# The causal mask of a chunked scan: a product into the scores and a Relu ahead of the exponential, in place of a masking matmul

## What was changed

The block of zeros and -1e30 and its matmul are left out. The mask is now a 128x128 block of ones and zeros, multiplied into `cbm` by the instruction that copied `cbm` out of PSUM. Since the logs above the diagonal are now unmasked and positive, ScalarE first writes Relu(-log) from PSUM into `dec`, and then takes exp(-that) in place; the second waits for the first by a semaphore. The PSUM bank is free for the next logs after the Relu (`l_held`), no longer after the exponential.

```diff
@@ set-up (mamba_steps_phase)
-                dve.tensor_copy(m.mask[:, :], mask[:, :])
-                dve.tensor_copy(m.ident_bf[:, :], g.ident[:, :])
@@ ACT, exps
-                        act.activation(dec[:, 4 * q:4 * q + 4, :], ps_l[n % 2][:, :]
-                                       .rearrange("p (h n) -> p h n", h=4), ACT.Exp).then_inc(l_exp, 1)
+                        part = dec[:, 4 * q:4 * q + 4, :]
+                        act.activation(part, ps_l[n % 2][:, :].rearrange("p (h n) -> p h n", h=4), ACT.Relu,
+                                       scale=-1.0).then_inc(l_held, 1)
+                        act.wait_ge(l_held, upto(i, NL, u, n + 1))
+                        act.activation(part, part, ACT.Exp, scale=-1.0).then_inc(l_exp, 1)
@@ DVE, take_cb
-                        dve.tensor_copy(cbm[:, :], ps_r[R_OF["cb"][n]][:, 0:CHUNK]).then_inc(cbm_done, 1)
+                        dve.tensor_tensor(cbm[:, :], ps_r[R_OF["cb"][n]][:, 0:CHUNK], m.mask[:, :], ALU.mult)\
+                           .then_inc(cbm_done, 1)
@@ PE, logs
-                        pe.matmul(bank[:, :], m.cs_l[:, :], m.cs_r[:, q * 512:(q + 1) * 512], start=True, stop=False)
-                        pe.matmul(bank[:, :], m.ident_bf[:, :], m.mask[:, :], start=False, stop=True)\
+                        pe.matmul(bank[:, :], m.cs_l[:, :], m.cs_r[:, q * 512:(q + 1) * 512], start=True, stop=True)\
                           .then_inc(l_done, 1)
@@ PE, exp_took
-                            pe.wait_ge(l_exp, upto(i, NL, u, k + 1))
+                            pe.wait_ge(l_held, upto(i, NL, u, k + 1))
@@ constants
-        "c_mask": np.tile(np.where(row <= col, 0.0, -BIG).astype(np.float32), (1, 4)),
+        "c_mask": (row <= col).astype(np.float32),
```

More of the change, by code:

```diff
@@ L1134 @@
 NPAR_K = 3
-BIG = 1e30
 def mamba_steps_phase(nc, g, m, c_neg_a, c_tri, c_after, c_sel_r, c_sel_l, c_mask, w_dt, dt_bias):
@@ L1147, in mamba_steps_phase @@
         tri = p.sb("tri", [P, CHUNK])
-        mask = p.sb("mask", [P, 4 * CHUNK])
         after_tri = p.sb("after_tri", [P, CHUNK])
@@ L1195, in _ @@
                 for dst, src in ((neg_a, c_neg_a), (tri, c_tri), (after_tri, c_after), (sel_r, c_sel_r),
-                                 (sel_l, c_sel_l), (mask, c_mask)):
+                                 (sel_l, c_sel_l), (m.mask, c_mask)):
                     sp.dma_start(dst[:, :], src).then_inc(loaded, 16)
@@ L1367, in mamba_groups_phase @@
         l_done = s("l_done")
+        l_held = s("l_held")
         l_exp = s("l_exp")
@@ L1715, in row @@
                     tap(b + 1, 9); silu(b + 1, 8); x_times_d(b + 1, 6)
-                for sem in (w_hi_done, tap_done, silu_done, xg_done, gate_done, btok_done, l_exp, hi_done, sq_done):
+                for sem in (w_hi_done, tap_done, silu_done, xg_done, gate_done, btok_done, l_held, l_exp, hi_done, sq_done):
                     act.sem_inc(sem, LEAD)
@@ L2080, in mamba_phase @@
             cs_l = p.sb("cs_l", [SEL_ROWS, CHUNK], BF16)
-            mask = p.sb("mask", [P, 4 * CHUNK], BF16)
-            ident_bf = p.sb("ident_bf", [P, P], BF16)
+            mask = p.sb("mask", [P, CHUNK])
         mamba_steps_phase(nc, g, Shared, c_neg_a, c_tri, c_after, c_sel_r, c_sel_l, c_mask, w_in[0], dt_bias)
```

## What the kernel has to compute

```
dA   = dt * A                         # dt > 0, A < 0
cs   = cumsum(dA, over the chunk)     # so cs falls along the chunk
seg  = cs[l] - cs[s]
Lmat = where(s <= l, exp(seg), 0)
scores = (C @ B^T) * Lmat
Ydiag  = scores @ (x * dt)
states = (B * decay)^T @ (x * dt)
Yoff   = (C @ state) * exp(cs)
Y      = Ydiag + Yoff + x * D
out    = norm(Y * silu(gate)) @ w_out
```

## Baseline

| what | value |
|---|---|
| median of the runs | 3154.11 us |
| the profiled execution's own time | 3145.39 us |
| its span | 3143.6 us |
| TensorE (PE) busy | 2820.9 us, 90% of the span |
| VectorE (DVE) busy | 1882.6 us, 60% |
| ScalarE (ACT) busy | 1477.7 us, 47% |
| GpSimd (POOL) busy | 1062.1 us, 34% |
| mean granted TensorE clock | 0.948 |
| `exps`, L1685, ACT | x256, 145.2 us; with x64 table loads of 1283 ns |
| `take_cb`, L1773, DVE | x64, 291 ns median |

### Profiler output for the unedited kernel

How to read it: one execution, slowest core, us unless ns; L and a number is a source line. 1 busy time by engine, 2 the same in 40 slices (tenths; PEclk the granted TensorE clock), 3 DMA queues, 4 the chain that set the end, 5 groups by cost and what they waited for, 6 DMA issues and landing times. The chain is left out here.

```text
span 3143.6 us, 47395 instructions
## 1 busy us (share of the span) xinstructions
PE 2820.9 (90%) x14440; PEld 2204.1 (70%) x14440; DVE 1882.6 (60%) x3613; ACT 1477.7 (47%) x2470; POOL 1062.1 (34%) x850
## 2 busy tenths in 40 slices
PE   7999999999969847999999998998998999999947
PEld 5777777777758645777777776776776776777735
DVE  3655566555544235766766667667667666667642
ACT  2443344433345025556456446545545645655531
POOL 1111111111000003554454454454454455445420
PEclk9999999999979958999999999999999999999966
DMA  3100010110022013222223122222222122222110
GB/s 118 51 30 30 27 33 27 30 30 27 4 74 70 8 48 116 61 66 82 65 59 89 55 62 83 58 58 87 59 59 79 59 74 69 66 64 75 46 53 27
DMA packets 111639, 179.02 MB, mean 57 GB/s; under 512 B 25264, under 2 KB 37408, under 8 KB 111200
## 3 DMA queue, kind: packets, MB, share of 16 engines
q1 hardware_dynamic: 111440, 176.51, 19.1%
HBM read 165.18 MB, written 11.27 MB: 56 GB/s over the span
## 5 line engine op out<-in xcount | busy, mean ns | idle before, releaser
L1538 POOL TENSOR_TENSOR scan_w_lo<-scan_w_raw,scan_w_hi 128x512 fp32r<-128x512 f32 x288 | 404.6, 1413 | 508.2 <-ACT scan_w_hi L1611 508.2
L87 PE MATMUL scan_ps_a<-all_xnT_hi,scan_w_hi 128*128 128x512 f32 x1152 | 481.2, 418 | 38.6 <-DVE scan_ones L1880 23.3
L89 PE MATMUL scan_ps_a<-all_xnT_hi,scan_w_lo 128*128 128x512 f32 x1152 | 453.6, 394 | 0.0
L88 PE MATMUL scan_ps_a<-all_xnT_lo,scan_w_hi 128*128 128x512 f32 x1152 | 452.8, 393 | 0.0
L1743 DVE SCALAR_TENSOR_TENSOR scan_cv<-scan_ps_a,scan_conv,scan_cv 128x511 f32<-128x511 f32 (+2 forms) x480 | 358.8, 748 | 153.5 <-ACT scan_cv L1640 142.2
L1783 DVE TENSOR_TENSOR scan_dec<-scan_dec,scan_cbm 128x512 f32<-128x512 f32 x256 | 280.0, 1126 | 29.5 <-ACT scan_dec L1685 29.4
L87 PEld LDWEIGHTS scan_ps_a<-all_xnT_hi,scan_w_hi 128*128 128x128 f32 x1152 | 218.3, 190 | 99.0 <-issue 27.9
L87 PE MATMUL scan_ps_out<-scan_wo_hi,scan_yg_hi 128*128 128x512 f32 x512 | 217.5, 425 | 70.9 <-DVE scan_yg_lo L1840 66.5
L519 ACT ACTIVATE attn_prob<-attn_prob,attn_row_min 128x128 f32<-128x128 f32 (+3 forms) x256 | 144.2, 563 | 259.4 <-DVE attn_row_min L617 256.2
L89 PEld LDWEIGHTS scan_ps_a<-all_xnT_hi,scan_w_lo 128*128 128x128 f32 x1152 | 218.1, 189 | 48.4
L88 PEld LDWEIGHTS scan_ps_a<-all_xnT_lo,scan_w_hi 128*128 128x128 f32 x1152 | 218.4, 190 | 45.1 <-issue 3.8
(11 more groups left out here) (237 smaller groups left out, 6539.3 us busy)
## 6 DMA issues: line engine op xcount, KB each, us to landing
scan_w_raw<-in_m_w_in SPq DMA_DIRECT2D x288, 256.0 KB, 2.7
scan_ecs<-ecs_scratch SPq DMA_DIRECT2D x96, 256.0 KB, 4.0
scan_wo_raw<-in_m_w_out SPq DMA_DIRECT2D x64, 256.0 KB, 2.8
attn_wq_raw<-in_w_qk SPq DMA_DIRECT2D x40, 256.0 KB, 2.8
attn_wo_raw<-in_w_o SPq DMA_DIRECT2D x32, 256.0 KB, 3.0
all_acc<-in_w_gate_up SPq DMA_DIRECT2D x24, 256.0 KB, 2.7
val_scratch<-attn_prob SPq DMA_DIRECT2D x16, 256.0 KB, 2.3
attn_val<-val_scratch SPq DMA_DIRECT2D x16, 256.0 KB, 2.6
```

Source lines behind the costliest of these rows:

```text
L87: pe.matmul(out, l_hi, r_hi, start=start, stop=False)
L88: pe.matmul(out, l_hi, r_lo, start=False, stop=False)
L89: return pe.matmul(out, l_lo, r_hi, start=False, stop=stop)
L1538: pool.tensor_tensor(w_lo[n % RING][:, :, :], w_raw[n % RAW][:, :, :], f32(w_hi[n % RING][:, :, :]), ALU.subtract).then_inc(w_lo_done, 1)
```

## Timing with the edit

The kernel needs nearly the same time, 0.28% more.

The changed kernel takes 3160.15 us in the median of 20 runs, the kernel before 3152.76 us in 20 runs beside it: a ratio of 1.0028, with a 95% interval of 1.0018 to 1.0038. It is slower by some 9 us.

What follows compares the result with a forecast made beforehand. TensorE was taken to bound the scan. Of a 56 us gross gain from dropped mask products, about half was to survive ScalarE's second pass: 3154 - 27 = 3127 us, range 3090 to 3165.

Steps and rivals of the forecast that it cites:

- TensorE bounds the scan: In the scan, TensorE is busy 1672 of 1770 us, ScalarE 983; dropping 256 mask products gains 56 us gross.
- the price of the second pass: On ScalarE, 0.6 to 0.7 us per block, some 165 us over the scan; about half of the 56 us kept.
- The rows without output weights should keep most of their 3.5 us.: In their 32 us stretch, ScalarE's work grows from 19.5 to 28 us, while TensorE needs 29.4, so most gain stays.
- Those with them should lose most of the gain to waits for the exponentials.: In rows with output weights, ScalarE's work per 32 us stretch grows from 23.8 to 32 us, against TensorE's 29.4.
- The mask product in VectorE's copy should cost nothing: Multiplying the mask in VectorE's copy was forecast to add no time.
- the Relu might bring table loads of its own: On ScalarE, a possible extra cost that would put the time above the strongest other way's 3186 us.
- The strongest other way: ScalarE paces every row's stretch with 12 of 16 exponentials; gain lost, each row 2 us more: about 3186 us.
- the guess of 0.6 to 0.7 us: On ScalarE, the second pass per 128x512 block: 594 ns for one, less some overlap, plus the wait for the first.

## Review

### Why the prediction was wrong

The main cause: the second pass over every block costs more than the mask products gave. With the products gone and one pass kept, the kernel took 3120.3 us against 3151.5 us, 0.9907 of the kernel before; with the second pass the ratio is 1.0028. So some 29 us were won and some 38 us lost.

- "TensorE bounds the scan", with a gross gain of 256 x 0.22 = 56 us. The 0.22 us hold, but not all 256 lie where TensorE sets the pace. In every row (one of the scan's 16 turns) its output projection waits for rounded outputs that VectorE makes, 66.5 us in all. VectorE works without a break from the row's sixth diagonal product to these outputs, and the last 64 mask products stand behind that diagonal product. Left out alone, in the last chunk, they gave 1.0003 of the time before, nothing. The other 192 are worth 42 us by their slots and gave 29 us: a little more is spent waiting for weighted blocks (2.8 to 5.2 us in all), and about 0.5 us a row with output weights goes between the sixth diagonal product and the projection; the rest was not traced.
- The step that failed most is the price of the second pass, put at half of the 56 us, that is 27 to 29 us, with no working for the half. It measured 38 us with the products gone, and 15 us with the products kept (3167.0 us, 1.0048). So gain and cost were not independent: with two passes, dropping the products gives only some 6 us. A reading that fits, though no run shows it alone, is that the products' slots were time in which ScalarE could catch up: it waited 63.7 us for logs before, 34.1 us with the second pass and the products, and 21.7 us in the changed kernel.
- "The rows without output weights should keep most of their 3.5 us." They kept nothing: from their first log product to their output projection they took 46.2 us against 45.6 before and 43.5 with one pass. ScalarE had time left there, as forecast, busy for 26.4 of 32 us. What cost them was mostly that each block came a pass later: when the pass was made after the block's release, into a buffer that nobody reads, these rows took 44.3 us. The reasoning weighed the sum of ScalarE's work against TensorE's and left out that a block must pass Relu, exponential and weighting, one after the other, just ahead of its product.
- "Those with them should lose most of the gain to waits for the exponentials." Right that they lose it, and more: 50.7 us against 49.5 before and 48.0 with one pass. But about half of the lost time there was no wait for exponentials. ScalarE, busy for 30.0 of 32 us, came late to the rounding of output weights; VectorE stood in its order behind that, and TensorE waited 13.3 us for diagonal parts that VectorE could have added earlier. Moving that one rounding down VectorE's order took the 13.3 us away and gave 3153.5 us, 1.0007, about 7 us better than the changed kernel.
- "The mask product in VectorE's copy should cost nothing": the trace agrees, it still takes 0.28 to 0.29 us. That the Relu might bring table loads of its own did not happen: 64 loads before, 64 after.
- The strongest other way was named, that ScalarE sets the pace of the crowded stretch in every row, with 3186 us. It is right for the rows with output weights, and its size is too large.

What stays open is how the 38 us divide exactly. The row times put about 2.7 us on each row of either kind. A kernel in which ScalarE made the pass only after it had released the block shows ScalarE's time to be the cause in the rows with output weights and mostly the block's lateness in the others, but there the banks of logs were also freed later. Nor is it settled how much of the 9 us is TensorE's clock, which is told at the end.

### What to carry to other kernels

Ahead of counting a saving on the busiest engine, look down its list of waits for the next one after the place of the saving: if the engine already waits there for another (here 66 us for the rounded outputs), what is saved between the last work that the other needs and that wait is worth nothing, and a longer wait can cost in turn, as the clock did here. A pass that is added to a less busy engine is not paid for by that engine's mean idle time: count its work in the crowded stretch, follow what stands behind it in the order of the engines that wait for it, and add its length to the way of the block itself. And a saving and a cost on two engines that feed each other are to be measured one at a time, since here each depended on the other being there (29 or 6 us for the one, 15 or 38 us for the other).

### What the runs showed of the hardware

Two passes of ScalarE in a row over the same block take more than twice one in a stream. In the changed kernel a Relu started at 2170.39 us, the exponential that needs it at 2171.00 us, and the next instruction at 2171.54 us:

```profile
2170.39 0.58 ACT L1683 ACTIVATE scan_dec<-scan_ps_l 128x512 f32<-128x512 f32 x1
2171.00 0.63 ACT L1686 ACTIVATE scan_dec<-scan_dec 128x512 f32<-128x512 f32 x1
2171.54 0.61 ACT L1608 ACTIVATE scan_w_hi<-scan_w_raw 128x512 fp32r<-128x512 f32 x1
```

That is 1.15 us for the pair; in all 192 pairs without a table load between them the exponential starts 0.61 us after its Relu. An exponential in a stream of the kernel before is followed by the next instruction after about 0.50 us. So the second pass adds some 0.65 us to ScalarE's queue, near the guess of 0.6 to 0.7 us.

TensorE's clock mostly fell from 2.4 to 1.2 GHz in the waits for the rounded outputs or just behind them, and the first output products then ran at the lower level. In row 8 of the kernel before, behind the wait of 5.47 us, 11 matmuls took 4.83 us at a granted share of 0.50, and 12 more of them a little later 2.60 us at 1.00 (stretch, TensorE's busy us and instructions, clock, DMA share, GB/s):

```profile
2192.67:2197.50 4.83, 4.83 (x11) 0.50 0.40 109
2198.00:2200.60 2.60, 2.60 (x12) 1.00 0.00 0
```

Over the scan TensorE was at 1.2 GHz for 89 us in the kernel before, 106 us in the changed kernel, 82 us with one pass and no mask product, and 130 us when GpSimd's order was moved in that kernel and the waits had become the longest. Of these, 68, 75, 75 and 123 us lie between 6 us ahead of the start of a row's first output product and 8 us behind it.

So the clock has a part in the result. In the mean it was 0.9455 over the 20 runs of the changed kernel, and 0.9470 over 19 runs of the kernel before that stood beside the experiments. Among the 20 runs, 0.001 less goes with about 2.9 us more, so an estimate from these numbers puts some 4 of the 9 us on the clock. What in the change lowers the clock was not tried apart from the rest.
